# A one-layer decoder on 8 cores: the 1 of the features moved to TensorE, three reads moved to PSUM, and a new order of all steps

## The diff under test

Four things are done.

- `kfeat` and `qfeat` first write 1 into their whole bank by a matmul in half precision (128 products of 1/16 and 1/8 make 1) and add the projection to it, so the bank holds x+1. ScalarE computes exp((x+1)-1) only, with a bias of -1; the Relu is gone. VectorE computes max(x+1, min(exp, 1)) and reads the bank itself.
- `queries` adds the bias `bq` by a matmul with the identity ahead of the projection; `qmax.0` on VectorE reads the queries in PSUM and no longer waits for ScalarE's copy (`heads.0`), which now comes after it.
- The centred values of a layer norm are written back to where they came from: for all but the third of the six, that is PSUM, and `apply` reads them there.
- The order of all steps is new, from the first to the last.

```diff
 ORDER = """
-    warm.0 shift.0 expand kq.0 kq.1 values elu.0.0 kfeat.0 qfeat.0 fill.3 exps.0.0 fill.0 elu.0.1 kfeat.1 kv.0 exps.0.1
-    mask.0 weight_halves K.0.0 exps.1.0 shift.1 K_high.0.0 divide.0 elu.1.0 K_full.0.0 rest.0.0 attend.0 K.0.1 turn_a.0
-    split.1.0 K_high.0.1 qbias.0 stats.0 apply.0 split.1.1 ones.0 out.0 copies stack.0 split.1.2 kv.1 copy_a.0 K_full.0.1
-    V.0.0 V_out.0.0 ones.1 rest.0.1 copy_x1.0 mask.1 qmax.0 K.0.2 turn_x1.0 K_high.0.2 heads.0 qfeat.1 queries.0 K_full.0.2
-    diag.0 rest.0.2 exps.1.1 highs.0 fill.2 V_out.0.1 M.0.0 M.0.1 elu.1.1 K_high.1.0 V.0.1 K.1.0 rest.1.0 V.0.2 lows.0
...
+    shift.0 warm.0 shift.1 expand kq.0 values exps.0.0 kfeat.0 kq.1 qfeat.0 kfeat.1 elu.0.0 exps.0.1 weight_halves kv.0
+    ones.0 K.0.0 elu.0.1 attend.0 ones.1 mask.0 divide.0 K.0.1 K.0.2 K_high.0.0 K_full.0.0 turn_a.0 qbias.0 copies K_high.0.1
+    stack.0 K_full.0.1 out.0 split.1.0 V.0.0 copy_a.0 elu.1.0 rest.0.0 stats.0 apply.0 exps.1.0 copy_x1.0 split.1.1 kv.1
+    turn_x1.0 rest.0.1 split.1.2 K_high.0.2 qfeat.1 K_full.0.2 queries.0 qmax.0 rest.0.2 split.2.0 M.0.0 fill.2 fill.0 fill.3
+    V_out.0.0 exps.1.1 M.0.1 M.0.2 V.0.1 mask.1 elu.1.1 split.2.1 K.1.0 V.0.2 qmax.1 highs.0 V_out.0.1 lows.0 heads.0 M.0.3
...
```

```diff
+        sixteenths, eighth, minus_one = sb("sixteenths", [P, P], F16), sb("eighth", [P, 1], F16), sb("minus_one", [P, 1])
...
             p, e = divmod(b, 2)
-            q = qh[:, p, SLOT * e:SLOT * e + N]
+            q = (qh[:, p, :] if b else banks[AT_BANK[0]])[:, SLOT * e:SLOT * e + N]
...
                         act.wait_ge(feat_ps, k + 1)
-                        nc.scalar.activation(e_buf[:, k, :], bank, ACT.Exp)
-                        nc.scalar.activation(r_buf[:, k, :], bank, ACT.Relu).then_inc(feat_act, 1)
+                        act.wait_ge(minus_one_set, 1)
+                        nc.scalar.activation(e_buf[:, k, :], bank, ACT.Exp, bias=minus_one[:, :]).then_inc(feat_act, 1)
...
                     if kind == "heads":
                         p = at[0]
+                        if p == 0:
+                            act.wait_ge(qmax_done[0], 2)
                         act.wait_ge(qn_ps, p + 1)
-                        nc.scalar.activation(qh[:, p, :], banks[AT_BANK[p]][:, 0:P], ACT.Identity, bias=w("bq")
-                                             ).then_inc(qh_done, 1)
+                        nc.scalar.copy(qh[:, p, :], banks[AT_BANK[p]][:, 0:P]).then_inc(qh_done, 1)
...
                     if kind == "kfeat":
                         p = at[0]
+                        if p:
+                            pe.wait_ge(kq_sb, 2 * p + 2)
+                        pe.wait_ge(unit_set, 2)
+                        nc.tensor.matmul(banks[KF_BANK[p]], sixteenths[:, :], eighth[:, :].to_broadcast([P, FF]), start=True, stop=False)
                         pe.wait_ge(kq_sb, 2 * p + (2 if p else 1))
                         pe.wait_ge(proj_set, 1)
-                        nc.tensor.matmul(banks[KF_BANK[p]], kT[:, p * P:(p + 1) * P], proj[:, :], start=True, stop=True
+                        nc.tensor.matmul(banks[KF_BANK[p]], kT[:, p * P:(p + 1) * P], proj[:, :], start=False, stop=True
                                          ).then_inc(feat_ps, 1)
...                        (qfeat: the same matmul of ones ahead of its four)
                     if kind == "queries":
                         p = at[0]
+                        nc.tensor.matmul(banks[AT_BANK[p]][:, 0:P], ident, w("bq").to_broadcast([P, P]), start=True, stop=False)
                         pe.wait_ge(x1T_sb, p + 1)
-                        nc.tensor.matmul(banks[AT_BANK[p]][:, 0:P], w("WqT"), x1T[:, p, :], start=True, stop=True
+                        nc.tensor.matmul(banks[AT_BANK[p]][:, 0:P], w("WqT"), x1T[:, p, :], start=False, stop=True
                                          ).then_inc(qn_ps, 1)
...
-                    dve.tensor_scalar(before_ln[:, n, :], to_norm(n), mv[:, n, 0:1], None, ALU.subtract).then_inc(ln_centred[n], 1)
+                    dve.tensor_scalar(to_norm(n), to_norm(n), mv[:, n, 0:1], None, ALU.subtract).then_inc(ln_centred[n], 1)
...
-                        dve.scalar_tensor_tensor(to, e_buf[:, k, :], 1.0, r_buf[:, k, :], ALU.min, ALU.add).then_inc(feat_done, 1)
+                        bank = banks[(AT_BANK if queries else KF_BANK)[p]]
+                        dve.scalar_tensor_tensor(to, e_buf[:, k, :], 1.0, bank, ALU.min, ALU.max).then_inc(feat_done, 1)
...
-                        dve.tensor_scalar(after_ln[:, k, :], before_ln[:, k, :], rstd[:, k:k + 1], None, ALU.mult).then_inc(ln_done[k], 1)
+                        dve.tensor_scalar(after_ln[:, k, :], to_norm(k), rstd[:, k:k + 1], None, ALU.mult).then_inc(ln_done[k], 1)
...
                     if kind == "qmax" and at[0] == 0:
-                        dve.wait_ge(qh_done, 1)
+                        dve.wait_ge(qn_ps, 1)
+                        dve.wait_ge(packed["c"], 16)
```

More of the change, by code:

```diff
@@ L108 @@
-    S.0.7
[L109 to L116, removed]
-    S.1.3
[L118 to L121, removed]
@@ L122 @@
-    S.1.8 PV.1.5 M.2.20 PV.1.6 M.3.0 rowmax.2
-    S.1.9
[L124 to L133, removed]
-    S.2.8
-    S.2.9 stats.2 diag.3 M.3.18 M.3.19 PV.2.4 PV.2.5 PV.2.6 M.3.20
@@ new lines @@
+    turn_x1.0 rest.0.1 split.1.2 K_high.0.2 qfeat.1 K_full.0.2 queries.0 qmax.0 rest.0.2 split.2.0 M.0.0 fill.2 fill.0 fill.3
+    V_out.0.0 exps.1.1 M.0.1 M.0.2 V.0.1 mask.1 elu.1.1 split.2.1 K.1.0 V.0.2 qmax.1 highs.0 V_out.0.1 lows.0 heads.0 M.0.3
+    K_high.1.0 attend.1 K_full.1.0 V_out.0.2 divide.1 M.0.4 M.0.5 rest.1.0 fill.5 K.1.1 M.0.6 turn_a.1 diag.0 M.0.7 M.0.8
+    K_high.1.1 copy_a.1 K.1.2 diag.1 K_full.1.1 stats.1 rest.1.1 out.1 fill.1 M.0.9 rest.1.2 M.0.10 K_high.1.2 K_full.1.2
+    apply.1 qbias.1 split.2.2 V_out.1.0 M.0.11 K_high.2.0 M.0.12 K_full.2.0 V.1.0 copy_x1.1 rest.2.0 V_out.1.1 M.0.13 K.2.0
@@ new lines @@
+    turn_x1.1 M.0.14 K_high.2.1 M.0.15 V.1.1 stack.1 M.0.16 M.0.17 split.3.0 V.1.2 V_out.1.2 M.0.18 highs.1 M.0.19 K.2.1
+    M.0.20 heads.1 rowmax.0 queries.1 M.1.0 M.1.1 K_full.2.1 M.1.2 K.2.2 place.0 K_high.2.2 K_full.2.2 V.2.0 placed.0
+    V_out.2.0 shift.2 M.1.3 M.1.4 V.2.1 M.1.5 stack.2 V_out.2.1
+    S.0.0 M.1.6 M.1.7
+    S.0.1 shift.3 M.1.8 M.1.9
+    S.0.2 V_out.2.2 V.2.2 K.3.0 rest.2.1 qmax.2 K_high.3.0 lows.1 split.3.1 K_full.3.0
+    S.0.3 M.1.10 M.1.11 PV.0.0 PV.0.1 split.3.2 M.1.12 M.1.13 K_high.3.1 K_full.3.1 K.3.1 M.1.14 M.1.15
@@ new lines @@
+    S.0.4
+    S.0.5 M.1.16 M.1.17 PV.0.2 PV.0.3 M.1.18 M.1.19
+    S.0.6 K_high.3.2 K.3.2 M.1.20 K_full.3.2 PV.0.4 rowmax.1 M.2.0
+    S.0.7
+    S.0.8 M.2.1 M.2.2 PV.0.5 fill.4 M.2.3 M.2.4 diag.2 PV.0.6 M.2.5
+    S.0.9
+    S.0.10 M.2.6 V_out.3.0 PV.0.7 M.2.7
+    S.0.11 angles_in rest.2.2 V_out.3.1 ones.2 placed.1 rest.3.0 V.3.0 V.3.1 rest.3.1 PV.0.8 place.1 PV.0.9 PV.0.10
+    coefficient PV.0.11 O.0
+    S.1.0 V.3.2 V_out.3.2
+    S.1.1 M.2.8 fill.7 M.2.9
+    S.1.2 M.2.10 PV.1.0
+    S.1.3
@@ new lines @@
+    S.1.4 M.2.11 M.2.12 PV.1.1 PV.1.2 M.2.13 M.2.14
+    S.1.5 rest.3.2 M.2.15
+    S.1.6 M.2.16 PV.1.3 PV.1.4 M.2.17
+    S.1.7
+    S.1.8 M.2.18 M.2.19 PV.1.5 M.2.20 PV.1.6 M.3.0 rowmax.2
+    S.1.9
+    S.1.10 qmax.3 stack.3 M.3.1 M.3.2 PV.1.7 placed.2 PV.1.8 place.2 PV.1.9 M.3.3
+    S.1.11 M.3.4 M.3.5 PV.1.10 M.3.6 O.1
+    S.2.0
+    S.2.1 PV.1.11 M.3.7 M.3.8 M.3.9
+    S.2.2 PV.2.0 PV.2.1 M.3.10 M.3.11
+    S.2.3
+    S.2.4 T.0 normalise.0 PV.2.2 M.3.12
+    S.2.5 copy_z.0 M.3.13 Z.0
+    S.2.6 M.3.14 PV.2.3 M.3.15 M.3.16
@@ L142 @@
+    S.2.7 residual_y.0 Y.0
+    S.2.8
+    S.2.9 stats.2 M.3.17 M.3.18 store.0 M.3.19 PV.2.4 PV.2.5 PV.2.6
+    S.2.10 M.3.20
+    S.2.11 PV.2.7 PV.2.8 rowmax.3 place.3 PV.2.9 PV.2.10 placed.3
+    S.3.0
+    S.3.1 PV.2.11 turn_x2.0 store.1
+    S.3.2 apply.2 O.2 turns.0 copy_x2.0 PV.3.0 O.3
+    S.3.3 PV.3.1
     S.3.4 hidden.0
-    S.3.5 PV.3.2
-    S.3.6 PV.3.3
-    S.3.7 PV.3.4
+    S.3.5
+    S.3.6 PV.3.2 PV.3.3
+    S.3.7 PV.3.4 ones.3 normalise.1
     S.3.8 PV.3.5
-    S.3.9 PV.3.6 O.3
-    S.3.10 PV.3.7
@@ L149 @@
[L149 to L152, removed]
+    S.3.9 PV.3.6 z.0
+    S.3.10 PV.3.7 diag.3
+    S.3.11 PV.3.8 PV.3.9 sine_table.0 stats.3 PV.3.10 PV.3.11 biases.0 T.1 sine.0 copy_z.1 bias_y.1 apply.3 relu.0 Z.1
@@ L153 @@
+    stats.4 Y.1 warm.1 copy_x2.1 fill.6 turns.1 sine.1 project.0 turn_x2.1 hidden.1 warm.2 warm.3 z.1 warm.4 warm.5 warm.6
+    warm.7 warm.8 biases.1 project.1 warm.9 apply.4 warm.10 warm.11 stats.5 relu.1 warm.12 apply.5 warm.13 warm.14 warm.15
 """
@@ L224, in build @@
         shared = sb("shared", [P, PBUF * HQ])
-        early = shared[:, 0:4 * PAIRS * H * FEAT].rearrange("p (a b c) -> p a b c", a=2, b=2 * PAIRS)
-        e_buf, r_buf = early[:, 0, :, :], early[:, 1, :, :]
+        e_buf = shared[:, 0:2 * PAIRS * H * FEAT].rearrange("p (b c) -> p b c", b=2 * PAIRS)
         probs = shared[:, :].rearrange("p (k n) -> p k n", k=PBUF)
@@ L314, in build @@
```

(12 more changed lines are left out.)

## What the kernel has to compute

```python
def reference(x, ctx_1024, ...):                # x 32x56x128, ctx 32x1500x128
    def _elu1(x):
        return jnp.where(x > 0, x + 1.0, jnp.exp(x))
    ...
    # linear attention: 16 heads of 8, 32 features a head
    q_proj = _elu1(jnp.einsum('bhnd,hdf->bhnf', q, proj_matrix))
    k_proj = _elu1(jnp.einsum('bhnd,hdf->bhnf', k, proj_matrix))
    kv = jnp.einsum('bhnf,bhnd->bhfd', k_proj, v)
    attn = jnp.einsum('bhnf,bhfd->bhnd', q_proj, kv)
    k_sum = k_proj.sum(axis=2)
    z = 1.0 / (jnp.einsum('bhnf,bhf->bhn', q_proj, k_sum) + 1e-08)
    ...
    # softmax attention of the 56 tokens over the 1500 rows of ctx
    scores = jnp.einsum('bhqd,bhkd->bhqk', qh, kh) / math.sqrt(DK)
    attn = jax.nn.softmax(scores, axis=-1)
    ...
    # feed-forward 128 -> 512 -> 128 with a sine between
    imag = w_imag * jnp.sin(theta + hidden * 0.1)
    ...
    x = _layernorm(x + _L0_attn_ref(x, ...))
    x = _layernorm(x + _L0_xattn_ref(x, ctx_1024, ctx_1024, ...))
    x = _layernorm(x + _L0_ffn_ref(x, ...))
    return x
```

## Where the time went without the edit

| | us |
|---|---|
| time, median of 3 runs | 117.93 (117.42 to 118.05) |
| the profiled execution: its own time | 117.55 |
| span of its slowest core (cores: 114.8 to 115.8) | 115.8 |
| PE busy (share of the span) | 109.5 (95%) |
| DVE busy | 89.0 (77%) |
| ACT busy | 81.5 (70%) |
| POOL busy | 49.4 (43%) |

### Profiler output for the unedited kernel

One profiled execution on the slowest core, in us unless ns is written; L12 is line 12 of the kernel. 1 busy time (PEld: TensorE's weight loads), 2 busy tenths in 40 slices (PEclk: granted clock), 3 DMA queues, 4 the chain that ended last, 5 costly groups with the idle time before them and its releaser, 6 DMA issues.

```text
span 115.8 us, 4141 instructions; the slowest of 8 cores (114.8 to 115.8 us)
## 1 busy us (share of the span) xinstructions
PE 109.5 (95%) x1693; PEld 76.2 (66%) x1693; DVE 89.0 (77%) x212; ACT 81.5 (70%) x132; POOL 49.4 (43%) x70
## 2 busy tenths in 40 slices
PE   6999999799999998988999999999999899998894
PEld 4786498474557676453588666667577586775782
DVE  3235879889999999999998999999998316047852
ACT  4148545777458799996874989798767899974450
POOL 8910267849859999899960000000007000001101
PEclk9999999999999999999999999999999999999999
DMA  3899930071830660027284000000000000000001
GB/s 109 176 288 300 317 125 3 0 263 37 285 83 0 208 195 6 0 78 251 79 268 132 6 6 0 0 6 6 0 6 3 6 0 6 6 3 0 23 0 28
DMA packets 3813, 9.57 MB, mean 83 GB/s; under 512 B 593, under 2 KB 1489, under 8 KB 3794
## 3 DMA queue, kind: packets, MB, share of 16 engines
q1 hardware_dynamic: 3794, 9.30, 26.7%
HBM read 4.56 MB, written 0.13 MB: 41 GB/s over the span
## 4 chain that ended last, share of the span: by engine, by line
issue 41%; PE 41%; POOL 11%; DVE 4%; ACT 1%; POOLq 0%
PE psum L612 6%; PE psum L726 4%; PE psum L755 4%; POOL k_hl L435 3%; PE psum L744 3%; DVE mx L977 3%; PE psum L740 2%; PE psum L720 2%; POOL q_max L452 2%; PE psum L626 2%; PE psum L712 2%; PE psum L643 2%; POOL q_diag L457 2%; PE psum L701 2%; PE psum L650 2%
## 5 line engine op out<-in xcount | busy, mean ns | idle before, releaser
L977 DVE TENSOR_REDUCE mx<-psum 128x1 f32<-128x500 f32 x84 | 51.5, 669 | 1.3 <-PE psum L755 0.9
L526 ACT ACTIVATE shared<-psum 125x896 f32<-125x896 f32 x48 | 41.2, 919 | 5.4 <-PE psum L784 5.1
L755 PE MATMUL psum<-k_hl,q_max 64*128 64x500 f16 (+1 forms) x84 | 23.6, 379 | 1.6 <-issue 0.8
L421 POOL TENSOR_TENSOR rstd<-mv,minus_half 128x1 f32<-128x1 f32 x6 | 3.3, 553 | 49.9 <-DVE mv L875 49.8
L801 PE MATMUL psum<-shared,v_ext 125*32 125x112 f32 x576 | 18.8, 263 | 0.1
L784 PE MATMUL psum<-q_diag,k_stack 64*128 64x112 f16 x384 | 17.9, 211 | 0.5 <-ACT q_diag L520 0.2
L435 POOL TENSOR_TENSOR k_hl<-k,k_hl 128x500 f16<-128x500 f32 x12 | 13.8, 1160 | 8.0 <-ACT k L507 8.0
L801 PEld LDWEIGHTS psum<-shared,v_ext 125*32 125x32 f32 x576 | 13.4, 109 | 4.0 <-issue 2.9
L784 PEld LDWEIGHTS psum<-q_diag,k_stack 64*128 64x128 f16 x384 | 12.1, 94 | 5.7 <-issue 2.1
L755 PEld LDWEIGHTS psum<-k_hl,q_max 64*128 64x128 f16 (+1 forms) x84 | 6.5, 93 | 10.5 <-DVE mx L977 4.3
L500 ACT ACTIVATE k_hl<-psum,weights_b 128x500 f16<-128x500 f32 x12 | 8.2, 679 | 5.6 <-PE psum L726 4.1
(11 more groups left out here) (157 smaller groups left out, 170.6 us busy)
## 6 DMA issues: line engine op xcount, KB each, us to landing
k_stack<-k_hl SPq DMA_DIRECT2D x24, 187.5 KB, 3.2
c_in<-ctx SPq DMA_DIRECT2D x2, 750.0 KB, 7.1
c_in<-ctx SPq DMA_DIRECT2D x3, 250.0 KB, 6.5
c_hl<-ctx SPq DMA_DIRECT2D x1, 750.0 KB, 10.7
weights_d<-pack_d SPq DMA_DIRECT2D x1, 576.5 KB, 11.2
weights_a<-pack_a SPq DMA_DIRECT2D x1, 328.0 KB, 3.0
weights_c<-pack_c SPq DMA_DIRECT2D x1, 270.0 KB, 6.8
weights_b<-pack_b SPq DMA_DIRECT2D x1, 192.5 KB, 5.6
```

The costliest lines, as they stand in the source:

```text
L526: nc.scalar.activation(probs[0:KP, n % PBUF, :].rearrange("p (h c) -> p h c", h=2), psum[0:KP, pair:pair + 2, 0:HQ // 2], ACT.Exp, scale=SCALE
L755: nc.tensor.matmul(bank[:, 0:CH], q_max[b][part, first:first + P], k_hl[b][part, 0, c * CH:(c + 1) * CH], start=True, stop=True).then_inc( ...
L977: dve.tensor_reduce(mx[:, b, r * KC + c:r * KC + c + 1], ring_bank(step)[:, 0:CH], AX.X, ALU.max).then_inc(mx_done, 1)
```

## Measured

Faster: a run takes 1.1% less time than it did.

| | before | changed |
|---|---|---|
| median time, us | 117.83 (117.42 to 118.05, 4 runs) | 116.43 (116.05 to 116.60, 4 runs) |
| the profiled execution: its own time | 117.55 | 116.30 |
| span of its slowest core (all cores) | 115.8 (114.8 to 115.8) | 114.5 (113.4 to 114.5) |
| PE, DVE, ACT busy | 109.5, 89.0, 81.5 | 110.0, 86.4, 79.0 |

The ratio is 0.9887, with a 95% interval from 0.9859 to 0.9914: 1.4 us faster. The granted TensorE clock was 1.0 on all cores, as before.

A forecast was written before the change was run, and what follows sets the result against it. VectorE and TensorE together were taken to bound the kernel from 22 us to near 90 us. Terms of -0.5 - 0.65 + 0.4 + 0.2 = -0.55 us, and -0.25 us more, gave -0.8 us: 117.1 us, from 116.0 to 118.4 us.

The forecast's parts named there:

- The stream of VectorE sets the rest: From 22 us to near 90 us: VectorE and TensorE bound the kernel, so earlier masked queries should move most of what follows.
- The Relu: 0.5 us: Ahead of the first feature step: without the Relu the first feature comes about 0.5 us earlier.
- The masked queries: at most 0.65 us: Batch 0's masked queries: ScalarE's 0.37 us copy and hand-over go, so they start at most 0.65 us earlier.
- TensorE's added matmuls: 0.4 of 1.4 us on the path: Ones and bias matmuls add some 1.4 us; first features' ones fall into waits, half the rest, about 0.4 us, counts.
- the forecast's two terms: Before batch 0's queries: about 0.5 us won by the missing Relu, about 0.4 us lost to TensorE's added matmuls.
- the way to the other side that the prediction named: TensorE pays all 1.4 us of added matmuls, new order opens gaps in VectorE's stream; near 118.9 us; slower: chance 0.19.
- The 118.9 us: Kernel time put on the slower outcome, with all 1.4 us of matmuls paid and gaps eating the earlier start.
- The order could not be costed: The new order of steps, most of the change by lines, was given no size, as the rows could not cost it.
- PSUM reads in the normalisations: 0.2 us lost: Normalisations reading PSUM: 0.05 us lost for each of four on the path, 0.2 us.
- ScalarE's freed time: 0.25 us: Four Relus gone from ScalarE's feature work make room for the K and V evictions: 0.25 us won.
- the path that was forecast: An earlier start of batch 0's masked queries moves VectorE's following stream, and with it most of the kernel, earlier.

## Looking back

### Why the direction was right and the forecast gain too small

The change made the kernel 1.4 us faster (117.83 to 116.43 us); 0.8 us was forecast, 117.1 us, within the range of 116.0 to 118.4 us. Start times on the slowest core, in us, of the kernels that were traced, and the median time of each (the kernel before took 117.57 to 117.59 us in these measurements):

| | first feature | queries' matmul | masked queries | first row maximum | last `apply` | time |
|---|---|---|---|---|---|---|
| before | 9.25 | 19.76 | 20.84 | 22.62 | 113.47 | 117.6 |
| new code, old order | 9.00 | 20.69 | 21.11 | 22.64 | 113.97 | 118.13 |
| old code, new order | 8.74 | 19.63 | 20.63 | 22.74 | 113.36 | 117.53 |
| changed | 8.32 | 19.83 | 20.25 | 21.46 | 112.17 | 116.43 |
| changed, masked queries read from SBUF | 8.61 | 20.12 | 20.84 | 22.80 | 113.23 | 117.32 |
| changed, a copy more, within PSUM | 8.38 | 19.89 | 20.59 | 21.66 | 112.37 | 116.48 |
| changed, features as before | 8.76 | 19.95 | 20.38 | 21.58 | 112.27 | 116.95 |

Cores start up to 1 us apart, so differences along a line are safer than those between lines; in the fifth line the core was 0.29 us behind at the first feature, up to which its kernel is the changed one.

**The main cause.** VectorE's stream of row maxima starts 1.16 us earlier (21.46 us instead of 22.62 us), and as VectorE and TensorE are full from there to the last row maximum near 88 us, all that follows moves by 0.85 to 1.3 us. The earlier start arises behind the queries' matmul of batch 0, which comes no earlier than before: with both operands in SBUF the two products of the masked queries took 1.47 us, the first standing still until GpSimd's running operation ended; with the queries read in PSUM they start sooner and take 0.75 us beside an equally busy GpSimd. Putting back the SBUF operand, and with it the wait for ScalarE's copy, cost 0.9 us of the 1.4 us (117.32 against 116.43 us), with products of 2.03 us. Keeping such a wait but with the copy in PSUM cost 0.05 us, within the noise. So it is where the operand lies, and not the wait for the copy. That it is GpSimd that is waited for was not tested by moving its work; it rests on timelines. With the features put back to two SBUF operands, their second k step took 0.84 to 1.22 us on the eight cores, the longer the earlier it started in GpSimd's operation, and ended 0.54 to 0.56 us after that operation on every core.

**The stream of VectorE sets the rest.** This step was right. The shift at the start arrives at the end almost whole: the closings of the four batch entries' maxima came 0.94, 1.25, 0.85 and 1.06 us earlier, the last operation 1.30 us.

**The Relu: 0.5 us.** About right for the step itself: the first feature came 0.42 us earlier than with the new order alone, and 0.44 us later with the features put back. In all it came 0.93 us earlier (9.25 to 8.32 us); the other 0.51 us are the new order's. None of it is left at the queries' matmul. What the features are worth at the end is 0.1 us in the trace and 0.5 us in the medians (116.95 against 116.43 us, ratios whose intervals just touch).

**The masked queries: at most 0.65 us.** This is the term that was mis-sized. The sum counted when the products start (20.84 us, with the queries there at 20.15 us) and took their length as fixed. They start 0.59 us earlier, as forecast, and are 0.72 us shorter: 1.31 us in place of 0.65. The sign stood in the trace of before. One operation type was stretched at some places and not at others (a cast of 500 elements 0.41 and 2.07 us, features of 512 elements 0.69 and 1.46 us), and where it was stretched GpSimd was at work. That cast also stood ahead of the masked queries in VectorE's order; with the new order it is over at 18.94 us.

**TensorE's added matmuls: 0.4 of 1.4 us on the path.** How much it is, the order decides. Five of the six added matmuls, 1.1 us, stand ahead of batch 0's queries. By the forecast's two terms, 0.5 us won and 0.4 us lost, the code would bring these queries 0.1 us earlier. It brings them 0.93 us later with the old order (19.76 to 20.69 us) and 0.20 us later with the new one (19.63 to 19.83 us). The new order starts the first feature's matmul 0.68 us earlier and moves 0.54 us of filling matmuls behind the first bounding product. The ones of the first k features did not fall into a wait, as was assumed: the features' matmul starts at 6.54 us behind them, and at 6.33 us with the order alone. With the old order the new code was slower than the kernel before (118.13 us, ratio 1.0053, 1.0036 to 1.0071), so the way to the other side that the prediction named is real, though only 0.5% deep. There the shorter masked queries made up for the later ones, the first row maximum came when it did before, and the time went behind it, in a stream of VectorE with more gaps: 91.3 us from it to the last `apply` instead of 90.9 us. The 118.9 us that the prediction put on this way is not what its terms add up to: 117.93 us and all 1.4 us are 119.3 us. And half of the matmuls beyond the first features' is nearer 0.5 than 0.4 us.

**The order could not be costed.** Right to say so, and the runs give its size: alone 1.0007 (0.9988 to 1.0026), together with the code 0.9887. It has no gain of its own; it hides what the code adds. Without the PSUM reads its masked queries took 2.18 us.

**PSUM reads in the normalisations: 0.2 us lost.** The loss is there, but smaller. An `apply` takes 0.35 us from PSUM against 0.28 us from SBUF. From the last copy of the attention's result to the last `apply` it is 11.48 us in the kernel before and with the new order alone, and 11.54 us in the changed kernel: 0.06 us for the three of the tail, and 0.07 us more for the one ahead of the queries. It was not run alone.

**ScalarE's freed time: 0.25 us.** Not shown. ScalarE's busy time fell from 81.5 to 79.0 us, but from the first row maximum to the last `apply` the kernel got only 0.14 us shorter (90.85 to 90.71 us), and with the order alone it was as short (90.6 to 90.9 us on the eight cores).

So the path that was forecast is the one that carried the gain, but the total owes something to misses that offset each other: 0.66 us more than forecast from the length of the masked queries, 0.5 us more from the order at the first feature, and against them the way from the first feature to the queries, longer by 1.0 us (10.51 to 11.51 us) where 0.4 us was put, and ScalarE's 0.25 us that does not show.

### What to carry to other kernels

When an engine's operation of one form has two durations in a trace, look at what its neighbour did in that window before taking the length as fixed: a VectorE operation with both operands in SBUF took up to twice its time and more beside a busy GpSimd (1.46 us for 0.69 us of features, 1.22 us for 0.28 us of a small product), and reading one operand where TensorE left it, in PSUM, cured that. Work moved to an engine that is full ahead of the critical hand-over delays it by nearly all of itself (0.93 of 1.1 us here) until something else is moved out from in front of it. So code and order are to be timed together as well as apart: ratios of 1.005 and 1.001 alone made 0.989 together.

### What was not expected of the hardware

VectorE's operation does not merely slow down beside GpSimd. In four cases it ended only 0.15 to 0.55 us after GpSimd's operation did, at most its own undisturbed length: the first product of the masked queries at 22.1 us (GpSimd until 21.7), with them put back to SBUF in the changed kernel both products, at 21.7 and 22.9 us (GpSimd until 21.3 and 22.7), the features at 15.36 us (GpSimd until 14.81). It works the other way round too: GpSimd's subtraction that ran against them took 1.45 us instead of 1.13 us. Not every overlap did so. A copy of 512 elements that had started 0.16 us before GpSimd's operation kept its 0.42 us (18.08 us in the kernel before), and the second product of the masked queries, both operands in SBUF, took 0.28 us inside a GpSimd memset (21.64 to 22.37 us).

A cast of one fp32 tensor from SBUF was hit as well, 2.07 us instead of 0.41 us: it started 0.17 us into GpSimd's subtraction and ended 0.27 us after the two memsets that followed it. The Trainium skill says in "VectorE: DVE Perf Modes", section "Mode 2×_2P — use both read ports for one tensor", that such a copy uses both read ports. Its 0.41 us against 0.67 us for the row maximum of as many elements in PSUM fits that, though these are two different operations.

The cores of one execution also start apart: the first features began 3.8 to 4.8 us after the first projection in the kernel before, and from the start of the masked queries to the last `apply` every one of its cores took 92.6 to 92.7 us (91.9 us in the changed kernel). The slowest core is the one whose first features came last.
